# First attention's queries and keys projected turned, and restacked by DMAs

**Trace summary.** The page is one execution under the profiler, slowest core; times in us unless marked ns, Lnnn a source line. Parts: engine busy times, 40 slices in busy tenths (PEclk is TensorE's granted clock), DMA queues, the critical chain, the costliest instruction groups (busy, mean ns, idle before and its releaser), DMA issues.

```text
span 447.6 us, 7678 instructions
## 1 busy us (share of the span) xinstructions
PE 384.9 (86%) x2846; PEld 294.3 (66%) x2848; DVE 324.9 (73%) x849; ACT 222.6 (50%) x422; POOL 106.9 (24%) x132
## 2 busy tenths in 40 slices
PE   3967676999798766689999899999989999999993
PEld 1634454676585544458976566677777888888883
DVE  3499989778857988966754898689396754857545
ACT  1287822656553696766646255455453244422320
POOL 5410002736922145207237500001011000001001
PEclk9999899999988988679999999999997999999998
DMA  6920020000000000000008995560000000000101
GB/s 179 297 94 2 2 77 4 4 4 4 1 1 1 1 2 0 0 1 0 2 1 188 213 185 111 105 172 2 3 0 0 1 1 0 2 0 1 47 1 47
DMA packets 18551, 19.67 MB, mean 44 GB/s; under 512 B 2700, under 2 KB 17364, under 8 KB 18260
## 3 DMA queue, kind: packets, MB, share of 16 engines
q1 hardware_dynamic: 17652, 18.93, 17.0%
q10 hardware_dynamic: 864, 0.27, 0.3%
HBM read 11.56 MB, written 1.05 MB: 28 GB/s over the span
## 4 chain that ended last, share of the span: by engine, by line
PE 59%; DVE 26%; ACT 5%; DMA 5%; issue 3%; POOL 1%; SPq 0%; ACTq 0%; DVEq 0%; POOLq 0%
PE PS L2589 14%; PE PS L2605 7%; DVE mx L1495 4%; DMA arena<-in_L_ffn_w 4%; PE PS L2529 3%; PE PS L2513 3%; PE PS L2246 3%; PE PS L2287 3%; PE PS L403 2%; DVE mx L1490 2%; PE PS L2000 2%; PE PS L2214 2%; PE PS L2256 2%; PE PS L2067 2%; PE PS L2013 2%
## 5 line engine op out<-in xcount | busy, mean ns | idle before, releaser
L1028 ACT ACTIVATE PT<-PS 128x512 f32<-128x512 f32 x96 | 53.5, 594 | 32.3 <-PE PS L2214 32.2
L2589 PE MATMUL PS<-arena_r 128*128 128x512 f32 x264 | 67.2, 406 | 0.0
L2589 PEld LDWEIGHTS PS<-arena_r 128*128 128x128 f32 x264 | 50.3, 196 | 10.0
L758 POOL TENSOR_SCALAR va<-mv 128x4 f32<-128x4 f32 x11 | 5.5, 501 | 180.0 <-DVE mv L1295 180.0
L2605 PEld LDWEIGHTS PS<-arena_r 128*128 128x128 f32 x264 | 34.3, 191 | 1.7
L1875 DVE TENSOR_TENSOR V<-PS,xb 128x512 f32<-128x512 f32 x21 | 14.5, 692 | 28.6 <-PE PS L2589 28.0
L2605 PE MATMUL PS<-arena_r 128*128 128x256 f32 x264 | 34.9, 283 | 0.0
L1229 ACT ACTIVATE V<-PS 128x512 f32<-128x512 f32 x22 | 13.2, 599 | 43.0 <-PE PS L2589 43.0
L2151 PE MATMUL PS<-masks,ident 128*128 128x512 bf16 x72 | 27.5, 382 | 4.1 <-DVE mx L1495 2.6
L885 ACT ACTIVATE arena<-PS 96x1024 bf16<-96x1024 bf16 (+5 forms) x36 | 24.8, 720 | 11.0 <-PE PS L2467 4.3
L777 POOL TENSOR_SCALAR_AFFINE_SELECT PT<-PT 128x512 f32<-128x512 f32 x16 | 11.9, 744 | 68.1 <-ACT PT L1028 67.8
(11 more groups left out here) (255 smaller groups left out, 922.4 us busy)
## 6 DMA issues: line engine op xcount, KB each, us to landing
arena<-arena SPq DMA_DIRECT2D x24, 260.0 KB, 5.5
arena<-in_L_ffn_w SPq DMA_DIRECT2D x2, 1408.0 KB
arena<-in_L_ffn_w SPq DMA_DIRECT2D x2, 1024.0 KB, 11.7
arena<-in_L_ffn_w SPq DMA_DIRECT2D x2, 704.0 KB, 6.2
arena<-in_fside_BxS2xS SPq DMA_DIRECT2D x1, 1024.0 KB, 12.1
out<-x SPq DMA_DIRECT2D x4, 256.0 KB, 2.2
x<-in_x SPq DMA_DIRECT2D x1, 768.0 KB, 8.5
arena<-in_L_attn_Wq SPq DMA_DIRECT2D x2, 256.0 KB, 4.1
```

Of the source, the lines that this page charges most:

```text
L1028: nc.scalar.activation(PT[:, n % 2, 512 * j:512 * (j + 1)], bank(3 + j), ACT.Exp, scale=NEG_SCALE)\
L2589: last = mm(bank(2 * (n % 2) + gu), wp[c][:, gu, c_ * P:(c_ + 1) * P], xp[5][:, c, blk * 512:(blk + 1) * 512], start=(step == 0 and c == 0 ...
```

**Old kernel.**

| | before |
|---|---|
| time, median of 3 runs | 446.31 us (445.5 to 448.42) |
| span of the profiled execution, a run of its own | 447.6 us |
| mean granted TensorE clock of that execution | 0.955 of full speed |
| PE busy | 384.9 us, 86% |
| DVE busy | 324.9 us, 73% |
| ACT busy | 222.6 us, 50% |
| POOL busy | 106.9 us, 24% |
| mean DMA rate | 44 GB/s |

**Task.**

```python
q = (jnp.einsum('bsd,ed->bse', x, Wq) + bq)      # likewise k and v
q = _rms_norm(q); k = _rms_norm(k)               # over the 16 columns of a head
q = _apply_rope(q, cos, sin); k = _apply_rope(k, cos, sin)
q = q * q_gain[None, :, None, None]
attn = jnp.einsum('bhqd,bhkd->bhqk', q * HD ** -0.5, k)
attn = jax.nn.softmax(jnp.where(causal, attn, -jnp.inf), axis=-1)
```

**Modification.** The queries of a batch, and the keys of all four, become five units of 128 partitions by 512 columns, with tokens along the columns. The weights are evicted in the order of half, column in the head, head, so that the projection comes out turned. ScalarE squares a unit and swaps its partition halves for the rotation; TensorE sums the squares by products with a table of heads; VectorE takes the roots with tokens on partitions; GpSimd repeats each scale 16 times, and TensorE turns the scales into the unit's own bank. Three pieces of each unit are written once, and 30 DMAs put them at the six rows of each stack: 24 for the queries on SyncE's queue, 6 for the keys on ScalarE's. The values are projected by products of their own. Scores of a batch wait for that batch's copies and the keys'. The idle products are gone, ScalarE's sums of absolute values and VectorE's thresholds move behind the first scores, and so does the transpose of the output weights.

```diff
-        qst0 = carve(16384, [P, 2, 2 * H * STK], BF16)
-        Kh0 = carve(8192, [P, B, KV0, S], BF16)
+        Kh0 = carve(8192, [P, KV0, B, S], BF16)
+        pieces0 = [carve(16384 + 768 * u, [P, 3, 2 * S], BF16) for u in range(UNITS)]
...
+        Q_SLOTS = {"hi": (0, 1, 2), "mid": (3, 4), "lo": (5,)}
+        K_SLOTS = {"hi": (1, 3, 5), "mid": (2, 4), "lo": (0,)}
+        def restack0(eng, u, part):
+            eng.wait_ge(A[0][part], u + 1)
+            for slot in (K_SLOTS if u == KEYS else Q_SLOTS)[part]:
+                if u == KEYS:
+                    to = Kh0[slot:STK:PIECES].rearrange("p h b s -> p (h b s)")
+                else:
+                    to = Qh[slot:STK:PIECES, u - 1 if u else 0].rearrange("p h s -> p (h s)")
+                eng.dma_start(to, piece0(u, part)).then_inc(restacked0(u), 16)
...
 # SyncE
+            for u, part in ((0, "hi"), (0, "mid"), (0, "lo"), (2, "hi"), (2, "mid"),
+                            (2, "lo"), (3, "hi"), (3, "mid"), (3, "lo"), (4, "hi"), (4, "mid"), (4, "lo")):
+                restack0(sp, u, part)
+            mrow_dmas(sp, 0, 0)
+            mrow_dmas(sp, 0, 1)
             late_loads(sp)
+            mrow_dmas(sp, 0, 2)
+            mrow_dmas(sp, 0, 3)
...
 # GpSimd
+            def widen_scales(u):
+                pool.wait_ge(A[0]["scales"], 1 if u < 3 else 2)
+                for m in range(2):
+                    c0 = scale_columns(u) + 16 * m
+                    last = pool.tensor_copy(scales_wide[u][:, m].rearrange("p k (d h) -> p k d h", h=8),
+                                            qrs[:, c0:c0 + 16].rearrange("p (k h) -> p k h", k=2).unsqueeze(2)
+                                            .to_broadcast([P, 2, HD, 8]))
+                last.then_inc(A[0]["widened"], 1)
+            def low(u):
+                pool.wait_ge(A[0]["mid"], u + 1)
+                pool.tensor_tensor(piece0(u, "lo")..., left0[u], piece0(u, "mid")..., ALU.subtract).then_inc(A[0]["lo"], 1)
+            for u in range(3):
+                widen_scales(u)
+            low(0)
+            low(KEYS)
+            widen_scales(3)
+            widen_scales(4)
+            for u in range(2, UNITS):
+                low(u)
...
 # ScalarE
+                    squares_and_swap(0)
+                    squares_and_swap(KEYS)
+                    squares_and_swap(2)
+                    values_out()
+                    squares_and_swap(3)
+                    high(0)
+                    high(KEYS)
+                    middle(0)
+                    high(2)
+                    middle(KEYS)
+                    restack0(act, KEYS, "hi")
+                    restack0(act, KEYS, "mid")
+                    squares_and_swap(4)
+                    restack0(act, KEYS, "lo")
+                    middle(2)
+                    high(3)
+                    high(4)
+                    middle(3)
+                    middle(4)
...
 # VectorE
+                    rotate(0)
+                    rotate(KEYS)
+                    rotate(2)
+                    root_mean_squares(0)
+                    rotate(3)
+                    scaled(0)
+                    scaled(KEYS)
+                    remainder(0)
+                    scaled(2)
+                    remainder(KEYS)
+                    rotate(4)
+                    remainder(2)
+                    root_mean_squares(1)
+                    scaled(3)
+                    scaled(4)
+                    remainder(3)
+                    remainder(4)
...
 # TensorE
-                    idle_products(1, 18)
-                    stack_transposes(0)
-                    stack_transposes(1)
...
-                    idle_products(1, 10)
-                    stack_transposes(2)
-                    stack_transposes(3)
+                    project_queries(0)
+                    project_keys()
+                    project_queries(1)
+                    project_values()
+                    sum_squares(0)
+                    sum_squares(KEYS)
+                    sum_squares(2, True)
+                    project_queries(2)
+                    for u in range(3):
+                        spread_scales(u)
+                    project_queries(3)
+                    sum_squares(3)
+                    sum_squares(4, True)
+                    for u in range(3, UNITS):
+                        spread_scales(u)
...
 # scores
+                    elif g == 0:
+                        pe.wait_ge(restacked0(queries_of(b)), 16 * PIECES)
+                        if b == 0:
+                            pe.wait_ge(restacked0(KEYS), 16 * PIECES)
```

More of the change, by code:

```diff
@@ L75, in post_ln_decoder_two_layers @@
         res = sb("res", [P, 2, 2, D])
[L78 removed]
+        QKV = D + 2 * P + KV0 * HD
+        wqkvT = sb("wqkvT", [P, DC, QKV])
         woT = [sb("woT0", [P, DC, D]), sb("woT1", [P, DC, D])]
@@ L102, in post_ln_decoder_two_layers @@
         OT = sb("OT", [P, 2, DC, S])
-        qss = sb("qss", [P, 4 * (H + KV0)])
-        qrs = sb("qrs", [P, 4 * (H + KV0)])
-        qnt = sb("qnt", [P, 4 * (H + KV0)])
+        UNITS = B + 1
+        UH = 4 * 8
+        qss = sb("qss", [P, UNITS * UH])
+        qrs = sb("qrs", [P, UNITS * UH])
+        qnt = sb("qnt", [P, UNITS * UH])
         mx = sb("mx", [P, 2, 2, H])
@@ L192, in post_ln_decoder_two_layers @@
[L192 to L201, removed]
+        res_words = res[:, :, :, :].rearrange("p a b c -> p (a b c)")
@@ new lines, in post_ln_decoder_two_layers, with halves @@
+        on_words = on[:, :, :, :].rearrange("p a b c -> p (a b c)")
+        NB = D + P + KV0 * HD
+        bias3 = carve(25088, [3, NB], BF16)
+        ones16 = carve(25088 + NB // 2, [3, S], BF16)
+        gain8 = carve(25440, [P, UH])
+        by_head = carve(25440 + UH, [P, 8])
+        bias_turned = PT[0:3, 0, 0:NB]
+        bias_rem = PT[0:3, 1, 0:NB]
+        bias_hi, bias_mid, bias_lo = (PT[0:3, 1, o:o + NB // 2].bitcast(BF16) for o in (NB, NB + NB // 2, 2 * NB))
+        def halves(a, off):
+            return a[:, off:off + 512].rearrange("p (m s) -> p m s", m=2)
@@ new lines, in post_ln_decoder_two_layers @@
+        squares = [halves(PT_words, 512 * u) for u in range(UNITS)]
+        turned_u = [halves(att_words, 512 * u) for u in range(4)] + [halves(res_words, 0)]
+        swapped_u = [halves(on_words, 0), halves(on_words, 512), halves(res_words, 512)]
+        left0 = [carve(22528 + 512 * u, [P, 2, S]) for u in range(4)] + [OS[:, :, :]]
+        rope_wide = carve(22528 + 1536, [P, 2, 2, HD * 8])
+        scales_wide = [PT_words[:, 512 * u:512 * u + 512].rearrange("p (m k n) -> p m k n", m=2, k=2) for u in range(UNITS)]
@@ L300, in post_ln_decoder_two_layers @@
         A = [{k: sem(f"l{L}_{k}") for k in
-              (("proj_read", "squared", "summed", "sq"), ("lat", "lat_ready", "sinks"))[L] +
-              (("stk_tr", "ev_act", "ev_dve"), ())[L] + ("proj", "v_ready", "hi", "rem", "mid", "lo", "smax", "mx", "mst", "mtr", "mT", "mrow", "sT", "pT", "av", "os", "ot2", "on",
+              (("proj_read", "squared", "swapped", "swap_read", "summed", "scales", "widened", "spread", "scaled", "v_proj"),
+               ("lat", "lat_ready", "sinks"))[L] +
+              ("proj", "v_ready", "hi", "rem", "mid", "lo", "smax", "mx", "mst", "mtr", "mT", "mrow", "sT", "pT", "av", "os", "ot2", "on",
                "otr", "OT")} for L in range(2)]
@@ L320, in group @@
             G.append((srcs, dst, rows, cols, half, need))
+        group([rope_wide[:, half, k, :] for k in range(2) for half in range(2)],
+              OT[:, 0, :, :].rearrange("p a b -> p (a b)"), P, 512, False, "ident")
         for dc in range(DC):
-            group([wq0n[:, r, dc * P:(dc + 1) * P] for r in range(3)], wqkvT[:, dc, :], P, 384, False, "l0")
+            group([wq0n[:, r, dc * P:(dc + 1) * P] for r in range(3)], dc, P, 384, False, "l0")
         group([wo0n[:, r, dc * P:(dc + 1) * P] for dc in range(DC) for r in range(2)],
@@ L394, in pe_groups @@
                     pe.wait_ge(w_loaded[need], LOADS[need])
+                if need == "ident":
+                    pe.wait_ge(ones_set, 5)
                 bk, _, _, prev = PLAN[k]
@@ L411, in within_halves, with turned_weights @@
             return a.rearrange("p (a d h) -> p a h d", h=HF, d=HD)
+        def turned_weights(dc, src):
+            w = wqkvT[:, dc]
+            pairs = [(w[:, 0:D].rearrange("p (m d h) -> p m d h", m=2, d=HD),
+                      src[:, 0:D].rearrange("p (h m d) -> p m d h", m=2, d=HD))]
+            for half in range(2):
+                pairs.append((w[:, D + half * P:D + (half + 1) * P].rearrange("p (d h k) -> p k d h", h=KV0, k=2)[:, half],
+                              src[:, D:D + KV0 * HD].rearrange("p (h d) -> p d h", d=HD)))
+            pairs.append((w[:, D + 2 * P:QKV], src[:, D + KV0 * HD:D + 2 * KV0 * HD]))
+            return pairs
         def evac_groups(eng, copy, lo, hi, name):
@@ L418, in evac_groups @@
```

(203 more changed lines are left out.)

232 lines of the change are left out of this document (50 added, 182 removed).

**Effect.** Change in run time: +1.1%.

The changed kernel takes 452.69 us, the median of 4 runs (449.21 to 453.51), beside 447.22 us before: a ratio of 1.0109 (95% interval 1.008 to 1.0138), which is about 4.9 us of the time before; the two medians lie 5.5 us apart. The forecast was 441.0 us, with a range of 435 to 447. Each ratio uses the runs within 1.5% of their kernel's fastest, which leaves out five of the ten runs, the profiled one among them, where the values alone are moved, one of ten where idle products fill the waits, and none elsewhere.

The account below looks back on a forecast made before the run. No one engine was taken to bound the front, but a chain across engines, then VectorE's maxima; VectorE free at 54 instead of 60 us, less thresholds of about 1.1, gave 446.3 - 5.3 = 441.0 us, range 435 to 447.

Parts of the forecast that it names:

- The removed work: Front: 160 transposes (10.5 us of TensorE) and their evictions go, ten of 1.02 us on ScalarE, ten of 0.68 on VectorE.
- TensorE is done with the first sums by 32 us: Front: from 17 us, the projection's products, the short values and the sums of squares hold TensorE until 32 us.
- sixteen products of 256 columns: Projection on TensorE: each priced at two thirds of a 384-column product's 0.57 us.
- VectorE goes through the units from 40 us and is free at 54: Front: VectorE turns, scales, takes remainders at about 0.7 us, repeats roots, awaits another widening; free at 54 instead of 60.
- The copies land in 3 to 5 us and bind nothing: Front: 30 copies of about 130 KB land in 3 to 5 us while later units are still being split.
- The way to the slower side: Front: slow GpSimd, or copies delaying the last keys past 64 us, gives about 450 us; slower by over 1%: chance 0.17.
- GpSimd's widening: Front, after the roots at 35 us: three units, each in two passes of 128x256 at 0.84 us, until 40.
- The maxima are the path behind the front: From 60 us VectorE's maxima run without a gap; savings reach the end only as far as VectorE begins them earlier.
- The last subtraction of the sum: End of the sum: thresholds, about 1.1 us, move behind the front, leaving some 5 of 6 us; 5.3 was subtracted.
- The forecast of 54 us: End of the front: VectorE is free for the first maxima of the scores at 54 us instead of 60.

**Why the prediction was wrong.**

The main cause of the slower time is the order of the work in the new front, on two engines. On TensorE the products of the values stand ahead of the first sums of squares, for which VectorE waited 8.1 us; on ScalarE five DMA issues stand ahead of the last unit's square and swap, for which VectorE waited 5.5 us, 3.0 of them behind the issues. TensorE's granted clock, at one half from 28.5 us, made the first of these waits longer. With these two orders alone exchanged, the kernel took 443.87 us, 0.9918 of the kernel before (0.9878 to 0.9958), where the change as it was took 452.69 us, 1.0109 of it, and the first maximum of the scores moved from 65.46 to 56.85 us.

- **The removed work: right, and worth nothing by itself.** VectorE's busy time fell from 324.9 to 312.7 us and ScalarE's from 222.6 to 213.2. Both stood in waits instead.
- **TensorE is done with the first sums by 32 us: the first step that failed.** They ended at 36.2. The granted clock fell to one half at 28.5 us, in the middle of the values: their tiles' pairs of products went from 0.59 to 1.05 us, and the sums took 5.29 us, where a run with the values moved behind them, and the clock full, took 2.85. The forecast took every duration from rows at full clock, and put the loss of the idle products at nothing. As an estimate from these figures, eight tiles of values at 0.72 us and sums of 2.85 would have ended at 32.8, so that the half clock is 3.4 us of the miss of 4.2. That it is a part is shown by the run with 12 products of 512 columns added among the values and the sums: the sums ended 1.2 us earlier in spite of the added work. Another term was too small as well: sixteen products of 256 columns were put at 0.38 us each, 6.1 in all, but that price is of one of the two records that the trace has for each product, and with their small products of the bias they took 9.1 us (15.1 to 24.2). A start at 15.1 instead of 17 us hid 1.9 of these 3.0.
- **VectorE goes through the units from 40 us and is free at 54: the step that failed most.** The sum added VectorE's passes and one wait for GpSimd, and left out that the rotation of each late unit waits for ScalarE's swapped copy. The first maximum came at 65.46 us. VectorE waited 2.8 us for the fourth unit, whose queries were projected at half clock, 5.5 us for the fifth, whose swap stood behind five of ScalarE's passes that write pieces and then behind 3.0 us of DMA issues of 0.61 to 0.83 us each, and 2.1 us for the second spreading. The swap moved ahead of the issues, alone, brought the first maximum 3.1 us earlier and the kernel from 1.0109 to 1.0049 of the time before.
- **The copies land in 3 to 5 us and bind nothing: right.** 24 of them landed in 2.5 us, less than forecast, and the keys' six in 4.1 (medians). In the change, and with the swap, the values or both moved, the first score followed the second spreading at once.
- **The way to the slower side: wrong mechanism.** It was to come from GpSimd's widening at twice the time of its additions, or from late keys. Six widening passes took 2.11 us in all, where 0.84 each, some 5 us, was forecast, and the copies were in time.
- **The maxima are the path behind the front: right.** The first maximum came 5.3 us later and the profiled span is 4.0 us longer. In between the lag was not constant: at a group of eight products of the outputs it was 8.4 us (from 97.53 to 105.97). From 120 to 140 us the granted clock was 0.85 before and 1.00 after, which may give a part of it back. The last subtraction of the sum was also off by a little: 6 us less 1.1 is 4.9, and 5.3 was taken off.

The mechanism as such, fewer evictions and copies that hide, could pay: with the orders repaired the first maximum comes 3.3 us earlier than before the change. The forecast of 54 us is still missed by 2.9. The copy of the mask told below is 1.0 of that; for the rest the chain runs through the values, at half clock from 43 us, ahead of the second spreading. What a full clock there would give could not be shown: idle products between the values did not hold it.

The Trainium skill, "DMA: Bandwidth & Descriptors", section "Issuing engines are not separate DMA queues", says that spreading issues over engines saves only the sequencer's time to start a DMA, "usually small relative to the DMA itself". The trace agrees in proportion, 0.61 to 0.83 us of issue beside 4.1 us to landing; but these issues stood in the stream of an engine that the chain needed, and five of them held its next pass up by 3.0 us.

**What to carry to other kernels.**

When work is handed to DMAs, their issues stay behind as work of the engine that issues them: put nothing behind them that another engine is waiting for, or give them to an engine that does nothing else (for the keys' copies this was not tried here). Sum a chain engine by engine in program order, and ask for each step not only how long it takes but when the last of its inputs leaves the other engine's queue. Work that the next stage does not need (the values here) belongs behind what it does need.

**What the runs showed of the hardware.**

In the changed kernel TensorE's granted clock fell from 1.00 to 0.50 at 28.5 us while TensorE was busy without a gap, in products of 64 columns that follow products of 256. In the run with idle products in TensorE's later waits it fell at 27.3 us, in the same products. Twelve products of 512 columns among the values and the sums put the fall off to about 34 us. The values are not needed for it: in the run with both orders changed and idle products added, it fell at 27.1 us, right behind the sums, products of 8 columns. There it fell again at 40.8 us, as the values began, and four products of 512 columns among them, the first at 42.9, did not bring it back.

A copy of 128x192 bf16 on VectorE, right ahead of the first maximum, took 0.20 us before the change and 1.18 us in the changed kernel (the third column is the engine; second column us):

```profile
64.20 1.15 POOL L792 TENSOR_TENSOR arena<-arena 128x512 bf16<-128x512 f32 x1 [2.36 <-ACT arena L935]
64.24 1.18 DVE L1668 COPY late_mask<-masks 128x192 bf16<-128x192 bf16 x1
```

GpSimd's subtraction began 0.04 us ahead of the copy, and the copy ended 0.07 us after it. In five of the other runs the copy began 0.03 or 0.04 us behind it too and took 1.18 or 1.19 us. In the run with idle products in TensorE's waits the copy began first, 0.12 us ahead of GpSimd, and took 0.20 us:

```profile
64.22 0.20 DVE L1668 COPY late_mask<-masks 128x192 bf16<-128x192 bf16 x1
...
64.34 1.16 POOL L792 TENSOR_TENSOR arena<-arena 128x512 bf16<-128x512 f32 x1 [1.89 <-ACT arena L935]
```

The Trainium skill, "SBUF — State Buffer", section "Who interferes with whom", says that a VectorE copy in a two-port mode and GpSimd lock each other out of a shared pair of ports, and that whoever issues first keeps it for the whole instruction. The trace agrees, with 0.20 and 1.18 us for the same copy by which of the two began first; that the copy ran in such a mode no row here shows.
